# Keeping silu in the gate bank and the exact activation in the up bank of a split-precision mixture-of-experts kernel

### What does this kernel compute?

```
weight_matrix = top 4 of 16 experts (from the best 2 of 4 groups), sigmoid scores, normalised, times 2.5
act    = silu(h @ gate_w[n].T) * (h @ up_w[n].T)          # 16 experts, F_MOE = 128
routed = sum over n of  weight_matrix[:, n] * (act @ down_w[n].T)
out    = routed + shared expert (the same formula, F_SHARED = 256, weight 1)
x      = x + tanh(g_ffn) * out
```

### What was edited?

For routed experts silu is written back into the gate bank, and `weighted` reads that bank. `act_f` and `silu_g` are gone. `act_hi` is written straight from the multiplication, rounded as it is written; a second multiplication with the same operands writes the exact value over the up bank; `act_lo` is that bank less `act_hi`. Shared and late steps put silu into `weighted`. Since the banks are now held longer, gate(k+2) waits for the exact activation of step k (`act_done`), and up(k+2) for `act_lo` of step k.

```diff
+        def shared_or_late(first):
+            return first in WEIGHTED_LAST or first < NSH or NF <= first < NF + NSH
...
             def step(k, par, first):                       # ACT
                 act.wait_ge(gate_done, k + 1)
-                if first >= 2:
+                routed = not shared_or_late(first)
+                if not routed and first >= 2:
                     act.wait_ge(act_done, k - 1)
-                nc.scalar.activation(silu_g[:, par, :], gate_ps[par][:, :], ACT.Silu).then_inc(silu_done, 1)
+                nc.scalar.activation(gate_ps[par][:, :] if routed else weighted[:, par, :], gate_ps[par][:, :], ACT.Silu).then_inc(silu_done, 1)
...
-                    nc.vector.tensor_tensor(weighted[:, par, :], silu_g[:, par, :], w_row[:, par, :], ALU.mult)\
+                    nc.vector.tensor_tensor(weighted[:, par, :], gate_ps[par][:, :], w_row[:, par, :], ALU.mult)\
                       .then_inc(weighted_done, 1)
                     dve.wait_ge(weighted_done, routed - len(WEIGHTED_LAST))
-                    gated = weighted
                 dve.wait_ge(up_done, k + 1)
                 if first >= 2:
-                    dve.wait_ge(actlo_done, k - 1)
-                for toks in spans(first):
-                    ins = nc.vector.tensor_tensor(act_f[:, par, toks], up_ps[par][:, toks], gated[:, par, toks],
-                                                  ALU.mult)
-                    if not late:
-                        ins.then_inc(act_done, 1)
+                    dve.wait_ge(down_done, k - 1)
                 if late:
-                    link(ins)
+                    link(nc.vector.tensor_tensor(weighted[:, par, :], up_ps[par][:, :], weighted[:, par, :], ALU.mult))
...
-                    ins = nc.vector.tensor_tensor(act_f[:, par, :], act_f[:, par, :], row, ALU.mult)
-                    ins.then_inc(act_done, 1)
-                if first >= 2:
-                    dve.wait_ge(down_done, k - 1)
-                for s, toks in enumerate(spans(first)):
-                    dve.wait_ge(act_done, k + (s + 1))
-                    nc.vector.tensor_copy(act_hi[:, par, toks], act_f[:, par, toks]).then_inc(acthi_done, 1)
+                else:
+                    row = up_ps[par][:, :]
+                for toks in spans(first):
+                    nc.vector.tensor_tensor(act_hi[:, par, toks], row[:, toks], weighted[:, par, toks], ALU.mult)\
+                      .then_inc(acthi_done, 1)
+                for toks in spans(first):
+                    nc.vector.tensor_tensor(up_ps[par][:, toks], row[:, toks], weighted[:, par, toks], ALU.mult)\
+                      .then_inc(act_done, 1)
                 for s, toks in enumerate(spans(first)):
                     dve.wait_ge(acthi_done, k + (s + 1))
-                    nc.vector.tensor_tensor(act_lo[:, par, toks], act_f[:, par, toks],
+                    dve.wait_ge(act_done, k + (s + 1))
+                    nc.vector.tensor_tensor(act_lo[:, par, toks], up_ps[par][:, toks],
                                             act_hi[:, par, toks].bitcast(F32), ALU.subtract).then_inc(actlo_done, 1)
...
                 if first >= 2:                             # PE, before gate(k)
-                    pe.wait_ge(silu_done, k - 1)
+                    pe.wait_ge(act_done, k - 1)
...
                 if first >= 2:                             # PE, before up(k)
-                    pe.wait_ge(act_done, k - 1)
+                    pe.wait_ge(actlo_done, k - 1)
                 product(k, up_ps[par][:, :], C * P, moving, par).then_inc(up_done, 1)
```

More of the change, by code:

```diff
@@ L123, in build @@
         w_row = sb("w_row", [P, 2, HTOK])
-        silu_g = sb("silu_g", [P, 2, HTOK])
         weighted = sb("weighted", [P, 2, HTOK])
-        act_f = sb("act_f", [P, 2, HTOK])
         act_hi, act_lo = sb("act_hi", [P, 2, HTOK], F32R), sb("act_lo", [P, 2, HTOK], F32R)
@@ L529, in step @@
                 dve.wait_ge(silu_done, k + 1)
-                gated = silu_g
                 late = first in WEIGHTED_LAST
-                if not late and not (first < NSH or NF <= first < NF + NSH):
+                if not shared_or_late(first):
                     routed = k + (1 - NSH if first < NF else 1 - 2 * NSH)
                     dve.wait_ge(row_in[par], 8 * (routed - (1 - par)))
-                    nc.vector.tensor_tensor(weighted[:, par, :], silu_g[:, par, :], w_row[:, par, :], ALU.mult)\
+                    nc.vector.tensor_tensor(weighted[:, par, :], gate_ps[par][:, :], w_row[:, par, :], ALU.mult)\
                       .then_inc(weighted_done, 1)
                     dve.wait_ge(weighted_done, routed - len(WEIGHTED_LAST))
-                    gated = weighted
                 dve.wait_ge(up_done, k + 1)
                 if first >= 2:
-                    dve.wait_ge(actlo_done, k - 1)
-                for toks in spans(first):
-                    ins = nc.vector.tensor_tensor(act_f[:, par, toks], up_ps[par][:, toks], gated[:, par, toks],
-                                                  ALU.mult)
-                    if not late:
-                        ins.then_inc(act_done, 1)
+                    dve.wait_ge(down_done, k - 1)
                 if late:
-                    link(ins)
+                    link(nc.vector.tensor_tensor(weighted[:, par, :], up_ps[par][:, :], weighted[:, par, :], ALU.mult))
                     if first == NSH:
@@ L859, in finish @@
                 if b >= 2:
-                    pe.wait_ge(silu_done, 2 * NF - 3 + b)
+                    pe.wait_ge(act_done, 2 * NF - 3 + b + b % 2)
                 for i in range(2):
```

### What does the profiler show before the change?

The page is one execution under the profiler, slowest core; times in us unless marked ns, Lnnn a source line. Parts: engine busy times, 40 slices in busy tenths (PEclk is TensorE's granted clock), DMA queues, the critical chain, the costliest instruction groups (busy, mean ns, idle before and its releaser), DMA issues.

```text
span 204.2 us, 2910 instructions
## 1 busy us (share of the span) xinstructions
PE 186.4 (91%) x809; PEld 142.1 (70%) x809; DVE 173.8 (85%) x332; ACT 83.5 (41%) x164; POOL 95.0 (46%) x101
## 2 busy tenths in 40 slices
PE   7899799859999979897999798999999999999992
PEld 5555578638687657575778566788888888888871
DVE  0859968999899889999889999998988989889853
ACT  2448527323349633333438314233333433434210
POOL 2252352723741746464444534446665466654500
PEclk9999979999999999999999999999999999999998
DMA  6977000003853525250211000321121122221403
GB/s 152 319 226 220 21 0 0 0 0 76 290 159 128 164 98 167 88 171 12 92 62 51 0 3 0 100 62 51 62 78 65 51 51 78 75 53 51 154 0 106
DMA packets 10264, 18.06 MB, mean 88 GB/s; under 512 B 1741, under 2 KB 3789, under 8 KB 10254
## 3 DMA queue, kind: packets, MB, share of 16 engines
q1 hardware_dynamic: 9760, 17.37, 26.7%
q10 hardware_dynamic: 494, 0.57, 1.3%
HBM read 16.82 MB, written 1.11 MB: 88 GB/s over the span
## 4 chain that ended last, share of the span: by engine, by line
PE 48%; DVE 36%; DMA 5%; issue 5%; ACT 3%; DVEq 1%; POOL 0%; SPq 0%; ACTq 0%
PE bank L794 26%; PE bank L838 14%; DVE act_hi L563 5%; DVE act_f L544 4%; DVE act_lo L566 4%; DVE weighted L536 4%; DMA xs<-x_in 3%; DVE logit L495 2%; DVE stats L458 2%; DMA w_row<-weight_rows 2%; PE bank L741 1%; PE bank L724 1%; PE bank L871 1%; DVE ln L470 1%; DVE x L514 1%
## 5 line engine op out<-in xcount | busy, mean ns | idle before, releaser
L279 POOL TENSOR_TENSOR w_lo<-w_raw,w_hi 128x256 fp32r<-128x256 f32 (+1 forms) x72 | 83.6, 1178 | 69.2 <-ACT w_hi L322 68.3
L322 ACT CAST w_hi<-w_raw 128x256 fp32r<-128x256 f32 (+2 forms) x72 | 36.7, 514 | 61.0 <-PE bank L838 36.1
L794 PE MATMUL bank<-hT_hi,w_hi 128*128 128x512 f32 x142 | 56.5, 398 | 0.0
L794 PE MATMUL bank<-hT_lo,w_hi 128*128 128x512 f32 x142 | 56.3, 396 | 0.0
L794 PE MATMUL bank<-hT_hi,w_lo 128*128 128x512 f32 x142 | 44.6, 395 | 0.0
L566 DVE TENSOR_TENSOR act_lo<-act_f,act_hi 128x512 fp32r<-128x512 f32 (+1 forms) x37 | 39.6, 1073 | 1.2
L380 ACT ACTIVATE silu_g<-bank 128x512 f32<-128x512 f32 x36 | 21.6, 600 | 31.9 <-PE bank L794 31.8
L794 PEld LDWEIGHTS bank<-hT_hi,w_lo 128*128 128x128 f32 x142 | 26.7, 188 | 6.4
L794 PEld LDWEIGHTS bank<-hT_hi,w_hi 128*128 128x128 f32 x142 | 26.7, 188 | 6.4
L838 PE MATMUL bank<-act_hi,w_hi 128*128 128x512 f32 (+1 forms) x74 | 23.6, 400 | 8.0 <-DVE act_hi L563 7.9
L794 PEld LDWEIGHTS bank<-hT_lo,w_hi 128*128 128x128 f32 x142 | 26.7, 188 | 6.1
(11 more groups left out here) (103 smaller groups left out, 143.8 us busy)
## 6 DMA issues: line engine op xcount, KB each, us to landing
w_row<-weight_rows SPq DMA_DIRECT2D x31, 256.0 KB, 3.2
w_raw<-w_in SPq DMA_DIRECT2D x18, 384.0 KB, 3.7
xs<-x_in SPq DMA_DIRECT2D x4, 256.0 KB, 5.9
out<-x SPq DMA_DIRECT2D x4, 256.0 KB, 2.8
cw<-ctxw_in ACTq DMA_DIRECT2D x1, 276.2 KB
vec<-vecs_in ACTq DMA_DIRECT2D x1, 265.0 KB, 5.6
weight_rows<-w_blk SPq DMA_DIRECT2D x4, 16.0 KB
gw<-route_in ACTq DMA_DIRECT2D x1, 16.0 KB, 6.2
```

Of the source, the lines that this page charges most:

```text
L279: nc.gpsimd.tensor_tensor(w_lo[:, par, cols], w_raw[:, bass.ds(n, 1), cols].rearrange("p o c -> p (o c)"), w_hi[:, par, cols].bitcast(F32) ...
L322: nc.scalar.copy(w_hi[:, par, cols], w_raw[:, bass.ds(n, 1), cols].rearrange("p o c -> p (o c)"))\
L794: last = nc.tensor.matmul(dst, w[:, par, w0 + c * P:w0 + (c + 1) * P], m, start=i == 0, stop=i == len(parts) - 1, skip_group_check=True)
```

### How long did it take before?

| what | value |
|---|---|
| median of 3 runs | 205.99 us (205.96 to 206.59) |
| span of the profiled execution, first to last instruction | 204.2 us |
| PE busy | 186.4 us, 91% |
| DVE busy | 173.8 us, 85% |
| POOL busy | 95.0 us, 46% |
| ACT busy | 83.5 us, 41% |
| granted PE clock, mean | 0.987 |
| a DMA of a row of routing weights, issue to landing | 3.2 us |

### Did it help?

Run time went down by 3.8%.

The changed kernel takes 198.17 us (median; 198.12 to 199.0), the kernel before beside it 206.29 us. The ratio is 0.962 with a 95% interval of 0.959 to 0.965. Run once more, beside the last experiments, it took 198.14 us, a ratio of 0.956 (0.953 to 0.959): the time is the same, and it is the kernel before that was slower there (207.37 us). The span of the profiled execution went from 204.2 to 196.4 us. The forecast was 198.1 us for the time and 196.35 us for the span.

The account below looks back on a forecast made before the run. DVE bounds the kernel through attention and routing stretches, PE alone in the second half; terms -1.8 - 5.0 - 1.3 + 0.25 = -7.85 us take the span from 204.2 to 196.35, plus 1.8 gives 198.1 us; range 195.6 to 202.8.

Parts of the forecast that it names:

- A: Steps 0 to 3, to 53.9 us: cheaper DVE steps, partly ahead of the routing weights' DMA, give -1.8 us.
- B: Steps 4 to 11, 53.9 to 94.50 us: DVE steps of 2.73 us, less 0.8 back at step 7, give -5.0 us.
- C: Steps 15 to 18, from 107.9 us: steps 16 and 17 become 2.73 us each, giving -1.3 us.
- the end: Last step, in halves of 256: casts become multiplications, so the first half's `act_lo` comes later, +0.25 us.
- A step of 2.73 us clear of POOL: Four DVE operations per routed step: 2.73 us and nothing for POOL, 0.15 us more than a clean old step.
- Rival 3: DVE's write into the bank it reads takes up to two passes: about 206 us, chance 0.05; slower, 0.07.
- rival 2: PE becomes the bound throughout, nearly all of its 10 us of gaps go: 196 us, chance 0.20 less for it: 0.10.
- rival 1: POOL's collisions move to DVE's other pieces, half of B's 7.0 us coming back: 201.5 us, chance 0.20.
- Silu of step 7: In B, ACT's silu ends at 64.4 us while DVE would be ready at 63.2; 0.8 us of gain comes back.
- PE's new waits: PE's gate(k+2) and up(k+2) waits are already met behind down(k), which waits for `act_lo`(k): no cost.
- Contention: DVE operations reading two SBUF tiles, and the cast, lose time when POOL reads SBUF; B's collisions were 7.0 us.
- head start: Opposing explanation set up for the experiments: `act_hi` comes first after the up product, so PE begins the down product sooner.

Follow-up runs that it names:

- e2: Kernel before with only the exact product written over the up bank, the cast and `act_lo` reading it; silu and `weighted` in SBUF: 201.41 us, ratio 0.974.
- d1: Changed kernel with a fifth DVE operation per step, the product written once more to a spare tile ahead of `act_hi`: 213.27 us, ratio 1.029.
- p1: Kernel before with POOL's subtractions cut to 32 columns each: median 195.31 us, ratio 0.936.
- u2: Changed kernel with the exact product written to SBUF instead of the up bank, so `act_lo` reads two SBUF tiles: 204.24 us, ratio 0.988.
- p2: Changed kernel with POOL's subtractions cut to 32 columns each: 192.55 us, ratio 0.932.
- e3: Kernel before with only `act_hi` written directly as a rounded product, the exact product behind it in SBUF: 205.84 us, ratio 0.995.
- q1: Kernel before with a second 128x256 POOL subtraction per step into a spare tile: 212.22 us, ratio 1.024.
- i1: Changed kernel with the last step's operations reordered by halves and the last routing piece ahead of step 1: 201.07 us, ratio 0.972.
- e1: Kernel before with only silu of routed experts put into the gate bank and `weighted` reading it: 205.07 us, ratio 0.986.
- q2: Changed kernel with a second 128x256 POOL subtraction per step into a spare tile: 200.77 us, ratio 0.970.

### Why was the prediction right?

The sum, -7.85 us, was right to 0.1 us, but not each of its terms; that their errors cancel so closely is luck. Measured between the same events of both chains:

| stretch | forecast | measured | how |
|---|---|---|---|
| start of the chain's DVE part | 0 | +0.40 | 34.98 against 34.58; the first input came later |
| A, to `weighted` of step 4 | -1.8 | -0.7 | 53.58 - 34.98 against 53.90 - 34.58 |
| B, to PE's gate(13) | -5.0 | -6.05 | 88.80 - 53.58 against 95.17 (94.50 + 0.67) - 53.90 |
| PE-bound, to the up product of step 15 | 0 | 0.0 | 101.52 - 88.80 = 12.72 against 107.88 - 95.17 = 12.71 |
| C, to down(18) | -1.3 | -1.95 | 119.64 - 101.52 = 18.12 against 127.95 - 107.88 = 20.07 |
| transposes ahead of step 20 | 0 | +0.2 | 1.06 against 0.87 |
| the end | +0.25 | +0.26 | 3.13 against 2.87 |

Together -7.9, against a span that fell by 7.8.

- **A step of 2.73 us clear of POOL**: right to the hundredth. Three of the four forms had rows, and the fourth, the write into the bank it reads, was placed by the nearest of them: 0.69 us. Rival 3, the doubled pass, is dead.
- **A was over-estimated by 1.1 us.** (Its own terms add up to 1.9 us, not to the 1.8 stated.) DVE's part ahead of the DMA shrank by 1.3 us (10.2 against 11.5, forecast 1.6). But the row for step 3 took 3.80 us to land, not 3.23, which gave 0.6 back, and the `act_hi` of step 3, the one that reads two SBUF tiles, met POOL for 1.07 us. The prediction counted 0.2 for that step and let the DMA's duration stand as fixed. Step 3 took 2.39 us, as long as before (2.38), not 2.1.
- **B was under-estimated by 1.05 us, because "DVE still ends last, by a little" was wrong.** The prediction let the other pieces keep their old collisions. Most of those went: the pieces behind steps 7, 9 and 11 take 1.26, 1.26 and 1.29 us, start to start, instead of 2.30, 2.58 and 2.67, together 3.7 us less (`attn_scale` 0.23 instead of 1.06, `ln` 1.37 instead of 2.75). DVE finished the layer norm at 86.5, not 87.7, and PE ended last, at 87.9, which is exactly 8 x 4.19 us after down(3). So in B it was rival 2. The timelines show why rival 1 failed here. Before, POOL's second pair began with the `ln` piece:

```profile
91.71 1.43 POOL L279 TENSOR_TENSOR w_lo<-w_raw,w_hi 128x512 fp32r<-128x512 f32 x1 [0.26 <-ACT w_hi L322]
93.31 0.89 POOL L279 TENSOR_TENSOR w_lo<-w_raw,w_hi 128x256 fp32r<-128x256 f32 x1 [0.17 <-ACT w_hi L322]
```

In the changed kernel `ln` runs from 85.09 to 86.46 us, between two pairs, of which the first stands beside the step's own four operations:

```profile
83.18 2.00 POOL L281 TENSOR_TENSOR w_lo<-w_raw,w_hi 128x512 fp32r<-128x512 f32 x2
87.33 1.99 POOL L281 TENSOR_TENSOR w_lo<-w_raw,w_hi 128x512 fp32r<-128x512 f32 x2 [2.15 <-ACT w_hi L324]
```

In e2 and d1, where PE still has gaps in that stretch, `ln` takes 3.01 and 2.91 us again.
- **C was under-estimated by 0.65 us.** The steps gave 1.0 us (step 16 0.8, step 17 0.3, step 15 back 0.15), and the routing pieces, which the prediction left as they were, another 0.9: behind step 15 4.49 us instead of 5.61, behind 17 2.47 instead of 3.14, but behind 16 2.47 instead of 1.54, since `masked` met POOL for 1.15 us. That is rival 1 and its opposite in neighbouring steps.
- **Silu of step 7** kept DVE waiting 1.93 us instead of the 1.2 forecast; PE had work through it, and it cost nothing.
- **PE's new waits** cost nothing: no gap of PE names them.
- **PSUM sources.** `weighted` out of the gate bank has its minimum at 0.679 us, against 0.682 out of SBUF in p1, so the duration of this form holds no surcharge, and the sum needs none. The estimate that the prediction worked out from the Trainium skill, "VectorE: DVE Perf Modes", the section on the TRN2 errata, was 200; the measurement decides against it. A cast out of the up bank takes 0.69 us in e2, where the one out of SBUF takes 0.43. The Trainium skill, "VectorE: DVE Perf Modes", in "Why PSUM operands drop a tier", says that a PSUM operand keeps a float32 operation at the single rate; e2 agrees.
- **Contention** as the cause, argued in the prediction from spreads, is shown by e2 and u2 together with the tile rows: `act_lo` and the cast lose their spread where they read a bank, and the time follows, with or without a head start. p1 and p2 agree with it, but can't tell it from a head start.

Open: what part of p2's further 5.6 us is DVE's other pieces and what is PE having `w_lo` sooner; how much e3 would gain, and q1 would lose less, with PE's clock intact.

### What carries over to other kernels?

Where VectorE sets the pace and GpSimd works beside it, look at the minimum, median and maximum of each VectorE operation, not at its mean: those of one shape whose maximum is twice their minimum are the ones that met GpSimd here, and giving them a PSUM operand can be worth it even when the operation gets longer at best (the cast went from 0.43 to 0.69 us, and the kernel gained 2.6%). Then ask in which phase the untouched pieces meet the other engine; here they were freed too where PE set the pace, and met it again when one operation more made VectorE the bound.

### What was not expected of the hardware?

- POOL gains too from being apart: its 72 subtractions, unchanged, went from 83.6 to 72.0 us busy (a 128x256 one from 0.95 to 0.74 us in the mean, a 128x512 one from 1.41 to 1.30).
- How long PE stands still doesn't decide by itself whether it loses its clock. At around 40 us it halved its clock (0.50 in the window from 44 to 46 us) in i1 after a stand of 4.1 us, in q1 after 2.9, in d1 after 2.1 and in e3 after 2.0. It kept it at 1.00 in the changed kernel after 1.4 us, but also after 2.5 us in the kernel before and in e1, after 2.2 in q2, 2.1 in e2 and 2.0 in u2. It fell later as well: in q1 after 2.3 us (at 80 us), in d1 after 1.4 and 1.3 us close together (at 57 us), in e1 after 1.3 and 0.4 us (at 117 us). What else decides was not tried. Where it fell, it was back within some 4 us; one window each of i1 and of e3:

```profile
43.60:47.40 3.80, 3.75 (x10) 2.96 (x11) 1.80 (x3) 0.40 (x1) 0.34 (x1) 0.57 0.38 74
```

```profile
34.50:53.90 19.40, 17.02 (x68) 12.70 (x66) 17.42 (x47) 5.98 (x11) 9.69 (x10) 0.91 0.21 70
```
